# Nine one-hot tables instead of ten, one output transfer, and first ids compared with constants

**Profiler page.** One profiled execution on the slowest core, in us unless ns is written; L12 is line 12 of the kernel. 1 busy time (PEld: TensorE's weight loads), 2 busy tenths in 40 slices (PEclk: granted clock), 3 DMA queues, 4 the chain that ended last, 5 costly groups with the idle time before them and its releaser, 6 DMA issues.

```text
span 410.5 us, 14146 instructions
## 1 busy us (share of the span) xinstructions
PE 360.7 (88%) x6136; PEld 323.2 (79%) x6136; DVE 264.7 (64%) x799; ACT 166.6 (41%) x229; POOL 260.8 (64%) x280
## 2 busy tenths in 40 slices
PE   1885899999999998999999988999799996989681
PEld 1665888989898888989898978988698986987571
DVE  4998798793869476865689375965549654642200
ACT  3666345543535344343535243244234433354020
POOL 6777777777777777777777777777777775000000
PEclk9999699999999999999999999999789998999997
DMA  7999853443333354334723383344523353000000
GB/s 189 239 251 239 207 122 91 95 91 79 87 84 83 94 65 93 79 93 80 94 71 96 77 56 105 78 93 79 85 71 85 87 69 51 3 2 3 3 0 0
DMA packets 25516, 36.65 MB, mean 89 GB/s; under 512 B 8464, under 2 KB 19728, under 8 KB 25456
## 3 DMA queue, kind: packets, MB, share of 16 engines
q0 software_dynamic: 8704, 17.84, 24.1%
q1 hardware_dynamic: 16752, 17.92, 18.1%
HBM read 35.73 MB, written 0.01 MB: 87 GB/s over the span
## 4 chain that ended last, share of the span: by engine, by line
PE 75%; DMA 7%; issue 7%; ACT 4%; DVE 3%; SPq 2%; ACTq 0%; DVEq 0%
PE embT_ps L320 37%; PE gram_ps L346 13%; PE h_ps L375 11%; PE h_ps L384 7%; DMA embT<-in_tbl 7%; PE embT_ps L330 6%; PE flat_ps L358 2%; ACT embT L499 2%; DVE one_hot L426 1%; ACT pairs L514 1%; DVE flat L455 1%; SPq L254 1%; DVE tbl L407 1%; ACT tbl L483 1%; SPq L247 0%
## 5 line engine op out<-in xcount | busy, mean ns | idle before, releaser
L297 POOL DMA_INDIRECT emb<-in_tbl,idx x272 | 259.9, 956 | 83.8 <-issue 81.1
L426 DVE TENSOR_SCALAR one_hot<-ids,row_of 125x256 fp32r<-125x256 int32 (+1 forms) x688 | 213.8, 384 | 55.5 <-PE embT_ps L320 52.0
L320 PE MATMUL embT_ps<-one_hot,tbl 125*128 125x256 f32 x1376 | 203.7, 300 | 20.7 <-DVE one_hot L426 19.6
L320 PEld LDWEIGHTS embT_ps<-one_hot,tbl 125*128 125x128 f32 x1376 | 182.0, 198 | 33.3 <-issue 14.3
L499 ACT COPY embT<-embT_ps 128x256 f32<-128x256 f32 x80 | 54.6, 682 | 159.3 <-PE embT_ps L320 159.3
L506 ACT COPY embT<-embT_ps 128x512 f32<-128x512 f32 (+1 forms) x80 | 87.9, 1101 | 1.5 <-PE embT_ps L330 1.4
L346 PE MATMUL gram_ps<-embT 128*27 128x27 f32 x4096 | 57.9, 193 | 15.3 <-issue 10.3
L346 PEld LDWEIGHTS gram_ps<-embT 128*27 128x27 f32 x4096 | 47.0, 105 | 30.9 <-issue 22.0
L375 PE MATMUL h_ps<-flatT,w_sb 126*128 126x256 f32 (+1 forms) x216 | 47.4, 374 | 0.0
L330 PE MATMUL embT_ps<-ident,emb 128*128 128x128 f32 x272 | 43.2, 275 | 0.0
L375 PEld LDWEIGHTS h_ps<-flatT,w_sb 126*128 126x128 f32 x216 | 38.0, 201 | 4.2
(11 more groups left out here) (19 smaller groups left out, 34.0 us busy)
## 6 DMA issues: line engine op xcount, KB each, us to landing
ids<-in_ids_hot SPq DMA_DIRECT2D x80, 128.0 KB
emb<-in_tbl,idx POOLq DMA_INDIRECT x272
embT<-in_tbl SPq DMA_DIRECT2D x7, 448.0 KB
embT<-in_tbl SPq DMA_DIRECT2D x3, 560.0 KB
w_sb<-in_W_ring SPq DMA_DIRECT2D x1, 756.0 KB
w_sb<-in_W_top SPq DMA_DIRECT2D x1, 512.0 KB
embT<-in_tbl SPq DMA_DIRECT2D x7, 52.0 KB
out_y<-y_sb SPq DMA_DIRECT2D x16, 0.5 KB
```

What stands on the lines that cost most here:

```text
L297: pool.indirect_dma_start(emb[:, t % EB, s, :], None, tables[f][:, :], bass.IndirectOffsetOnAxis(ap=idx[:, t, f:f + 1], axis=0),).then_inc ...
L320: mm = pe.matmul(out[:, 0:HN], tbl[0:ROWS, part, AT[o] + chunk, :], one_hot[0:ROWS, k % SLOTS, c, :], start=(chunk == 0 and part == 0), st ...
L426: done = dve.tensor_scalar(one_hot[0:ROWS, k % SLOTS, c, :], of, row_of[0:ROWS, KINDS.index(CH[o]), chunk:chunk + 1], None, ALU.is_equal)
```

**Starting point.**

| | before |
|---|---|
| median of three runs | 412.4 us |
| the profiled execution, its time / its span | 412.63 / 410.5 us |
| TensorE matmul busy | 360.7 us (88%), 6136 instructions |
| VectorE busy | 264.7 us (64%) |
| GpSimd busy | 260.8 us (64%), 280 instructions |
| ScalarE busy | 166.6 us (41%) |
| granted TensorE clock, mean share of full | 0.969 |
| chain that ended last: TensorE / DMA / issue | 75% / 7% / 7% |

**Computes.**

```python
e = jnp.stack([tbl_0[ids[:, 0]], ..., tbl_26[ids[:, 26]]], axis=1)   # 2048 x 27 x 128
dot = jnp.einsum('bnd,bmd->bnm', e, e)
z = flat[:, idx]                        # the 351 pairs i < j
h = jnp.concatenate([z, dense_ctx], axis=1)           # 367
h = jnp.maximum(h @ W_top1 + b_top1, 0.0)             # 512
h = jnp.maximum(h @ W_top2 + b_top2, 0.0)             # 256
y = h @ W_top3                                        # 2048 x 1
```

**Patch.** Table 8 (1250 rows, ten chunks) leaves the list of one-hot features, so its feature is gathered: 18 gathered features, whose last quad has two instead of one, and nine one-hot tables. The stores of one tile each are replaced: after the last tile TensorE turns the 128x16 outputs to 16x128, VectorE copies them to SBUF, and one transfer stores them. For the first two tiles ScalarE subtracts the partition's first row number from the ids while it makes floats of them, and VectorE compares with a constant instead of with a per-partition value. Layer 1 of tile 14 moves from behind the dots of tile 15 to before tile 15's last quad.

```diff
-ONE_HOT = (4, 13, 18, 19, 21, 22, 23, 5, 6, 8)
+ONE_HOT = (4, 13, 18, 19, 21, 22, 23, 5, 6)
...
         if t == T - 1:
-            after[3] += [("layer2", t - 3), ("ring", t - 1), ("flat", t - 1), ("layer2", t - 2)]
+            after[QUADS - 2] += [("layer2", t - 3), ("ring", t - 1), ("flat", t - 1), ("layer2", t - 2),
+                                 ("layer1", t - 1)]
...
-    END = [("dots", T - 1, 0, GROUPS32), ("layer1", T - 2), ("ring", T - 1), ("flat", T - 1), ("layer2", T - 2),
-           ("layer1", T - 1), ("layer2", T - 1)]
+    END = [("dots", T - 1, 0, GROUPS32), ("layer2", T - 2), ("ring", T - 1), ("flat", T - 1), ("layer1", T - 1),
+           ("layer2", T - 1)]
...
-        def store(sp, t):
-            sp.wait_ge(y_ready, t + 1)
-            sp.dma_start(y[t * TILE:(t + 1) * TILE, :], y_sb[:, t:t + 1]).then_inc(y_stored, 16)
...
-                while HT * HOTS[n][1] - 1 >= stored + 7:
-                    store(sp, stored)
-                    stored += 1
                 load_ids(n)
-            for t in range(stored, T):
-                store(sp, t)
-            sp.wait_ge(y_stored, 16 * T)
+            sp.wait_ge(y_in_rows, 1)
+            sp.dma_start(y.rearrange("(t c) o -> t (c o)", c=TILE), h2[0:T, 0:TILE]).then_inc(y_stored, 16)
+            sp.wait_ge(y_stored, 16)
...
+            pe.wait_ge(y_ready, T)
+            pe.transpose(flat_ps[0:T, 0:TILE], y_sb[:, :], ident[:, :]).then_inc(y_turned, 1)
...
-                        done = dve.tensor_scalar(one_hot[0:ROWS, k % SLOTS, c, :], of,
-                                                 row_of[0:ROWS, KINDS.index(CH[o]), chunk:chunk + 1], None,
-                                                 ALU.is_equal)
+                        columns = one_hot[0:ROWS, k % SLOTS, c, :]
+                        if n < O:
+                            done = dve.tensor_scalar(columns, of.bitcast(F32), float(chunk), None, ALU.is_equal)
+                        else:
+                            done = dve.tensor_scalar(columns, of, row_of[0:ROWS, KINDS.index(CH[o]), chunk:chunk + 1],
+                                                     None, ALU.is_equal)
...
+            dve.wait_ge(y_turned, 1)
+            dve.tensor_copy(h2[0:T, 0:TILE], flat_ps[0:T, 0:TILE]).then_inc(y_in_rows, 1)
...
-                act.copy(ids[0:ROWS, n % IDS, :].bitcast(F32), ids[0:ROWS, n % IDS, :]).then_inc(ids_as_floats, 1)
+                if n == 0:
+                    act.wait_ge(rows_ready, 2 * len(KINDS))
+                kind = KINDS.index(CH[HOTS[n][2]])
+                act.activation(ids[0:ROWS, n % IDS, :].bitcast(F32), ids[0:ROWS, n % IDS, :], ACT.Identity,
+                               bias=minus_row[0:ROWS, kind:kind + 1]).then_inc(ids_relative, 1)
```

More of the change, by code:

```diff
@@ L159, in dlrm_tower @@
         row_of = sb("row_of", [P, len(KINDS), max(CH)])
+        minus_row = sb("minus_row", [P, len(KINDS)])
         embT = sb("embT", [P, TB, TILE, PITCH])
@@ L203, in dlrm_tower @@
         staged = [sem(f"staged{o}") for o in range(O)]
-        ids_as_floats = sem("ids_as_floats")
+        ids_relative = sem("ids_relative")
         high_ready = sem("high_ready")
@@ L225, in dlrm_tower @@
         y_ready = sem("y_ready")
+        y_turned = sem("y_turned")
+        y_in_rows = sem("y_in_rows")
         y_stored = sem("y_stored")
@@ L266, in _ @@
             sp.dma_start(b2_sb[:, :], b2.to_broadcast([P, H2])).then_inc(weights_loaded, 16)
-            stored = 0
             for n in range(O, len(HOTS)):
-                while HT * HOTS[n][1] - 1 >= stored + 7:
-                    store(sp, stored)
-                    stored += 1
                 load_ids(n)
-            for t in range(stored, T):
-                store(sp, t)
-            sp.wait_ge(y_stored, 16 * T)
+            sp.wait_ge(y_in_rows, 1)
+            sp.dma_start(y.rearrange("(t c) o -> t (c o)", c=TILE), h2[0:T, 0:TILE]).then_inc(y_stored, 16)
+            sp.wait_ge(y_stored, 16)
         @block.gpsimd
@@ L415, in build @@
                 if n < O:
-                    dve.wait_ge(ids_as_floats, n + 1)
-                    of = of.bitcast(F32)
+                    dve.wait_ge(ids_relative, n + 1)
                 else:
@@ L464, in _ @@
             dve.wait_ge(rows_ready, len(KINDS))
+            for i in range(len(KINDS)):
+                dve.tensor_scalar(minus_row[:, i:i + 1], row_of[:, i, 0:1], -1.0, None, ALU.mult).then_inc(rows_ready, 1)
             for o in range(O):
@@ L484, in split_high, with relative_ids @@
                          raw(o, 0, ROWS).rearrange("p (c d) -> p c d", d=D)).then_inc(high_ready, 1)
-            def float_ids(n):
+            def relative_ids(n):
                 act.wait_ge(ids_loaded[n % IDS], 16 * (n // IDS + 1))
-                act.copy(ids[0:ROWS, n % IDS, :].bitcast(F32), ids[0:ROWS, n % IDS, :]).then_inc(ids_as_floats, 1)
+                if n == 0:
[3 more added lines that the diff above has]
+                               bias=minus_row[0:ROWS, kind:kind + 1]).then_inc(ids_relative, 1)
             def copy_hot(h, o):
@@ L533, in _ @@
             split_high(0)
-            float_ids(0)
+            relative_ids(0)
             for kind, *of in ORDER:
@@ L537, in _ @@
                     split_high(ahead)
-                    float_ids(ahead)
+                    relative_ids(ahead)
                     ahead += 1
```

**Effect.** The kernel now needs 3.9% less time.

The changed kernel took 396.9 us (median; 395.8 to 398.7) where the kernel before took 412.9 us beside it: a ratio of 0.961 with a 95% interval of 0.955 to 0.967. In a later session the changed kernel took 395.0 us and the kernel before 402.2, a ratio of 0.988 (0.981 to 0.995). The changed kernel hardly differs between the two sessions; the kernel before does, so that a gain of 16 us in the first is one of 7 us in the later one.

What follows compares the result with a forecast made beforehand. TensorE bounds the kernel before, with GpSimd close beside it; after the change TensorE waits for gathers in the last tiles. Last quad's gathers at 364, plus 34.5 us of work behind, minus 3, gives about 395 us, range 388 to 402.

Steps and rivals of the forecast that it cites:

- 21 us of work off TensorE: One-hot matmuls of table 8: 23.7 us less TensorE work, 2.5 us given back by sixteen transposes; TensorE alone ends at about 391.
- the single store changes the end by a microsecond at most: End of the kernel: one output store instead of one per tile shifts the end by at most a microsecond, either way.
- a gather every 1.26 us: GpSimd's gathers: sixteen more at 1.26 us each move the start of the last from 344.4 to 364.6 us.
- TensorE would catch up and wait for gathers: Last tiles: TensorE needs less for a tile than GpSimd, so it catches up and waits for gathers; no size given.
- the fourth quad of the last tile ready at 364 us: Last tile: the gathers of its fourth quad land at about 364 us.
- 31.5 us behind it (34.5 less 3): Work behind the last tile's fourth quad: 34.5 us as before, less 3 us.
- The sum: Whole kernel: 364 + 34.5 - 3, about 395 us.
- The constants: Start of the kernel: comparing with constants may speed VectorE, but much of that is already in TensorE's 21 us.
- Layer 1 of tile 14, moved ahead of the last quad: Last tile: this moved work may fill some of the 3.43 us of issue.
- The strongest way to slower: End: stays 66 us from the last gather, as gather waits delay each tile's later steps; 431 us. Slower by over 1%: 0.03.

**Why the time was right and the reason wrong.**

**The main cause is the single store, not the table.** The prediction gave 395 us because one one-hot table fewer takes 21 us of work off TensorE, of which the added gathers would leave some 17. The time was 396.9 us. But with the output store alone changed, the kernel took 388.8 us where the kernel before took 402.4 (ratio 0.968, 0.959 to 0.976); with the table alone swapped it took 409.8 us (1.020, 1.012 to 1.027); with the constants alone 401.9 us (0.999, 0.995 to 1.004). With the table put back into the changed kernel it took 388.1 us, against 395.0 for the changed kernel on that chip. The store brings about 13.6 us, and the swap costs about 7 us of that again. That the time came out is luck: the whole change is worth some 7 us in the later session (402.2 to 395.0), and the gain of 16 us in the first is larger because the kernel before was some 10 us slower there.

**The step that failed: "the single store changes the end by a microsecond at most".** It was never read from a row. The old kernel stores each tile's 128 outputs as 128 pieces of four bytes. At the end, the wait for the last of these was 7.0 us, against 1.0 us for one transfer of 16 rows of 512 bytes; the turn and copy for it cost 0.6 us. The trace of the kernel before had this: VectorE's last operation ends at 402.7 us in a span of 410.5. A kernel with the single store at the end and the small stores of the first fourteen tiles kept took 397.2 us where the kernel before took 402.2, so the end is worth about 5 us.

**What the prediction left out: the stores ahead of the end cost more than that.** Leaving out the small stores of the first fourteen tiles brings 8 to 9 us (397.2 us with them beside the single store, 388.1 and 388.8 without). That is shown by the runs. While small stores are in flight the DMA engines were busy 69 to 80% of the time instead of 30 to 37%, with no more bytes moved, and a gather's packet took 0.182 us on average instead of 0.131. But the busy share and the slow packets do not cost time by themselves. Two traces of one chip, one with the small stores (the constants alone changed, 402.6 us) and one with the single store (390.2 us), have TensorE equally far at 270 us, past five of the sixteen stores (205.69 and 205.75 us busy of 210), and TensorE waits for gathers 1.4 us in one and 1.2 in the other. It falls back 5.6 us between 270 us and its last turn of a gathered feature (371.8 against 366.2), and its dot products stalled 5.7 us without a named releaser, against 2.1. The stores share SyncE's queue with the loads of ids, but that is not it: TensorE waited 19.8 us for one-hot columns with the small stores and 21.7 without.

By which way the stores stall TensorE is only argued: in the trace of the kernel before a packet of the instruction queue, 16 KB, took 4.6% of 16 x 4 us = 2.9 us in the window from 380 to 384 us, which has two stores and the start of a 3.43 us stall; with the single store alone the packet at the same step took 1.9% of 16 x 3 us = 0.9 us, and the stall there was 2.06 us. The Trainium skill, on its page "Runtime: NRT & Kernel Launch" under "Instruction fetch mechanics", says that each engine's sequencer refills its instructions in blocks of 16 KiB through its own DMA queue. The packets of the instruction queue here have that size (0.79 MB in 48). The Trainium skill's page "DMA: Bandwidth & Descriptors", under "Specifications", says that pieces below 512 B are read, modified and written. That agrees with the busy engines and few bytes here, but no run varied the size of a piece.

**The gathers were forecast rightly, but not that they make the swap a loss.** The prediction had GpSimd issue a gather every 1.26 us and put the last at 364.6 us; it started at 366.3, and at 364.9 in the later session. It also said that TensorE would catch up and wait for gathers, which it does: 24.7 us. It then compared this end only with the end before, of 410.5 us, and not with where the same kernel would end without the swap. With the table back, the last gather starts at 347.5 us, TensorE waits 0.6 us for gathers in all, and the kernel ends 6.9 us earlier. There TensorE takes 21.9 us for a tile (the first turns of tiles 4 and 12 start at 109.2 and 284.4 us) and 17 gathers at 1.25 us take 21.3; 18 take 22.5, so the sixteen added gathers put GpSimd past what TensorE needed before the swap. With 14 of the 288 gathers left out of the changed kernel it took 379.6 us, 9.2 us less than the single store alone on the same chip: some of the swap's saving is there, and the gathers hide it.

**The saved TensorE work shrank, in part through the clock.** 160 one-hot matmuls less and 16 turns more were to be 21.2 us. Between the changed kernel and the same with the table back, TensorE's busy time differs by only 349.6 - 341.7 = 7.9 us; the mean granted clock is 0.957 in one and 0.991 in the other. The first session's trace shows one such place. TensorE had waited 2.24 us for a gather up to 357.7 us, the clock stood at half, the 1.2 GHz of its two levels, from 357 to 364 us, and twelve matmuls of layer 1 took 4.88 us instead of 2.86:

```profile
357.69 1.11 PE L325 MATMUL embT_ps<-ident,emb 128*128 128x128 f32 x4 [2.24 <-DMA emb<-in_tbl,idx]
...
359.76 4.88 PE L370 MATMUL h_ps<-flatT,w_sb 126*128 126x256 f32 x12
...
365.91 2.86 PE L370 MATMUL h_ps<-flatT,w_sb 126*128 126x256 f32 x12
```

```profile
360.00:364.00 4.00, 4.00 (x10) 0.51 0.22 53
364.00:368.00 4.00, 3.98 (x81) 1.00 0.23 56
```

The first is a stretch of the changed kernel's timeline, PE alone (start us, us, line, count, idle before), the second gives windows of it (us, busy us of PE with its count, its granted clock, DMA share, GB/s). How much of the missing saving is the clock was not isolated, and the clock does not set the time: four executions of the changed kernel in the later session, with mean clocks from 0.957 to 0.977, took 394.9 to 395.6 us.

**The sum came out by an offset.** The prediction had the fourth quad of the last tile ready at 364 us and 31.5 us behind it (34.5 less 3); the first session's trace of the changed kernel has 368.6 and 28.2. The first is late because the quad's last gather starts only at 363.8 us and a gather lands 3.4 us (median) after its issue, and because TensorE was then still at the slow layer 1; the second is short by the store. That the total came out within 2 us is an offset of 4.6 against 3.3 us and no merit of the terms. The sum, 395.5 us, is also one of spans, and the time is 1.9 us longer than the span (398.7 and 396.8 us in that execution).

**The smaller parts.** The constants made VectorE's comparisons of the first two tiles shorter (299 ns on average, against 384 over all before) and gave nothing that the runs can tell, as the prediction left open. Layer 1 of tile 14, moved ahead of the last quad, did not fill the 3.43 us of issue in the last dots: the changed kernel still has 2.52 us there. What the order alone is worth was not measured. Constants and order together seem worth under a microsecond: 388.1 us with the table put back into the changed kernel, 388.8 with the store alone, on two chips. The strongest way to slower, 431 us with the old distance of 66 us from the last gather to the end, did not come: the distance is 30.5 us.

**What stays open.** The kernel before took 412.9 us in the first session and 402 in the two later ones, the changed kernel 396.9 and 395.0. So the ratio of 0.961 holds for the first session and 0.988 for the later one. Beside the trace with the constants alone (402.6 us), that of the first session has TensorE busy 6.8 us longer (360.7 against 353.9) and 4.6 us more of unnamed stalls ahead of the dot products (10.3 against 5.7). What brought these was not tried.

**What to carry to other kernels.**

An engine that takes 21.3 us for a tile where the limiting one takes 21.9 is no reserve: before moving work onto it, put its new end beside the end that the rest of the kernel could have, and not beside the end that it has now. The gap between the last computation and the end of the span shows what the last small transfer costs. What the earlier ones cost, only a run without them tells: the DMA engines' busy share showed that they were there, and up to 270 us they cost TensorE nothing. When a change has several parts, one run of each alone shows what the sum hides; here a part that loses 7 us stood behind one that gains 13.6.

**What was not expected of the hardware.**

Sixteen transfers of 512 bytes each, in pieces of four bytes, cost a run of 402 us about 13 us: some 5 at the end, and 8 to 9 ahead of it, where TensorE fell back behind 270 us and stalled without a named releaser (5.7 us against 2.1). They also slowed the gathers' packets (0.182 instead of 0.131 us), for which TensorE waited hardly longer. And in the changed kernel a wait of TensorE of 2.24 us cost more than its length, since the clock was at half until 364 us and one step of layer 1 then took 4.88 us instead of 2.86.
